# Attention values with their denominators in one TensorE pass, divided in token order

**Trace summary.** How to read it: one execution, slowest core, us unless ns; L and a number is a source line. 1 busy time by engine, 2 the same in 40 slices (tenths; PEclk the granted TensorE clock), 3 DMA queues, 4 the chain that set the end, 5 groups by cost and what they waited for, 6 DMA issues and landing times. The chain is left out here.

```text
span 705.5 us, 18971 instructions
## 1 busy us (share of the span) xinstructions
PE 616.1 (87%) x7284; PEld 468.0 (66%) x7284; DVE 438.8 (62%) x1433; ACT 410.8 (58%) x508; POOL 243.2 (34%) x165
## 2 busy tenths in 40 slices
PE   0456487699999998999999999999999989899994
PEld 0243375378768876778678876787678756676663
DVE  0254446466687776877587848686777766455434
ACT  0544232478647954595459745885379547955660
POOL 6164120135324531353225422354145322322331
PEclk9999556899999999999999999999999999999998
DMA  7501000100010101000100110010100010000000
GB/s 192 158 24 34 21 18 24 40 3 27 14 43 4 42 9 47 3 18 26 38 18 4 41 29 27 4 41 17 39 4 18 10 30 4 17 2 1 2 16 16
DMA packets 30311, 19.80 MB, mean 28 GB/s; under 512 B 4616, under 2 KB 28920, under 8 KB 30232
## 3 DMA queue, kind: packets, MB, share of 16 engines
q1 hardware_dynamic: 22952, 13.39, 6.9%
q10 hardware_dynamic: 6992, 4.81, 2.3%
q0 software_dynamic: 288, 0.42, 0.3%
HBM read 8.85 MB, written 2.10 MB: 16 GB/s over the span
## 5 line engine op out<-in xcount | busy, mean ns | idle before, releaser
L588 ACT ACTIVATE g<-ps,b 128x512 f32<-128x512 f32 x256 | 168.0, 686 | 147.6 <-PE ps L825 145.6
L436 POOL TENSOR_TENSOR gl<-g,gh 128x1024 f16<-128x1024 f32 x64 | 136.4, 2132 | 256.1 <-ACT gh L579 256.1
L1140 DVE SCALAR_TENSOR_TENSOR acc<-ps,cw,acc 128x128 f32<-128x128 f32 x448 | 126.1, 344 | 110.0 <-PE ps L845 67.1
L845 PEld LDWEIGHTS ps<-w,g 128*128 128x128 f32 x1024 | 123.9, 194 | 17.7 <-issue 9.4
L845 PE MATMUL ps<-w,g 128*128 128x128 f32 x1024 | 127.4, 278 | 2.8 <-DVE acc L1140 2.4
L823 PE MATMUL ps<-x2h,w1h 128*128 128x512 f16 x256 | 99.0, 387 | 3.5 <-ACT g L588 3.1
L841 PE MATMUL ps<-w2h,gh 128*128 128x128 f16 x512 | 92.8, 224 | 8.1 <-POOL gl L436 4.2
L824 PE MATMUL ps<-x2l,w1h 128*128 128x512 f16 x256 | 98.2, 383 | 0.0
L825 PE MATMUL ps<-x2h,w1l 128*128 128x512 f16 x256 | 98.0, 383 | 0.0
L843 PE MATMUL ps<-w2h,gl 128*128 128x128 f16 x512 | 92.8, 224 | 0.0
L842 PE MATMUL ps<-w2l,gh 128*128 128x128 f16 x512 | 92.7, 224 | 0.0
(11 more groups left out here) (158 smaller groups left out, 916.2 us busy)
## 6 DMA issues: line engine op xcount, KB each, us to landing
q_rep<-qx SPq DMA_DIRECT2D x96, 32.0 KB
x<-in_x SPq DMA_DIRECT2D x8, 256.0 KB, 2.9
w_stage<-in_L_ffn_w ACTq DMA_DIRECT2D x1, 2048.0 KB, 17.8
q_swap<-q SPq DMA_DIRECT2D x16, 128.0 KB, 2.1
out<-fin SPq DMA_DIRECT2D x8, 256.0 KB, 2.2
k_rep<-kx SPq DMA_DIRECT2D x96, 19.2 KB
cx<-in_ctx SPq DMA_DIRECT2D x8, 154.0 KB
g<-in_L_ffn_w ACTq DMA_DIRECT2D x2, 512.0 KB, 11.6
```

What stands on the lines that cost most here:

```text
L436: pool.tensor_tensor(gl[:, j % SPLIT_RING, :, :], g32[:, e % RING, :, :], gh[:, j % SPLIT_RING, :, :], ALU.subtract).then_inc(s["lo"], 1)
L588: act.activation(g32[:, e % RING, h, :], bH[:, h, :], ACT.Gelu, bias=b1[:, e, h:h + 1], scale=1.0 / WS).then_inc(s["gelu"], 1)
L845: m = pe.matmul(o, g32[:, e % RING, h, tok], w2[:, j, h, :], start=(h == 0), stop=(h == HALF - 1))
L1140: m = dve.scalar_tensor_tensor(out=(acc_all if e == E - 1 else acc)[:, b, :], in0=bY[:, b * P:(b + 1) * P], scalar=cw[:, b, e:e + 1], in1= ...
```

**Starting point.**

| | before |
|---|---|
| time, median of 3 runs | 708.83 us (708.82 to 710.72) |
| profiled execution, its own time | 707.27 us |
| its span | 705.5 us |
| TensorE matmul busy | 616.1 us (87%) |
| VectorE busy | 438.8 us (62%) |
| ScalarE busy | 410.8 us (58%) |
| GpSimd busy | 243.2 us (34%) |
| mean granted TensorE clock | 0.945 |

**Reference program.**

```python
# x: (32, 128, 128), ctx: (32, 77, 128)
x = layernorm(x + linear_attention(x))
...
Q, K, V = heads(x @ Wq + bq), heads(ctx @ Wk + bk), heads(ctx @ Wv + bv)   # 16 heads of 8
attn = softmax(einsum('bhqd,bhkd->bhqk', Q, K) / sqrt(8))
out = einsum('bhqk,bhkd->bhqd', attn, V)
x = layernorm(x + out @ Wo + bo)
...
# experts: h = gelu(x @ w1[e] + b1[e]); acc += (h @ w2[e] + b2[e]) * combine[:, e]
x = layernorm(x + acc)
```

**Patch.** Each head gets 16 columns of the weights in the values matmul: its eight value channels, one column of ones, and seven that are zero. One matmul for each of 16 heads, where there were 16 for the values and 16 for the denominators, leaves values and denominator on neighbouring rows, two halves of eight heads each. ScalarE copies two sequences of that out of the accumulators (u), TensorE transposes the four 128x128 blocks to token order, and VectorE takes the reciprocal of one denominator for each token and head and multiplies. After both pairs, TensorE transposes the four blocks back and ScalarE copies them (ao_t) for the output projection. The places of nearly all steps are given anew, those of the lead-in and of the preparation of the weights too (the EARLY tables, HIGH_W, LOW_W and SCALE_W).

```diff
-PE_AT = dict(x_t=1, q=4, kv01=6, kv23=10, k_mean=14, kv=28, den=31, out=32, cx_t=41, v1=45, x1_t=53, k=52,
-             q_x=60, scores=(6, 8, 9, 10, 12, 15, 15, 16), max_t=17, scores_t=(24, 31, 33, 39), values=(33, 37,
-             42, 43), wo=47, x2_t=63, logits=0, c_t=58, b2=63, first=1, next=0, second=0)
-ACT_AT = dict(x_t=2, q=3, kv23=12, cx_t=44, x1_t=58, k=48, q_x=60, max_t=19, scores_t=(25, 31, 36, 37), x2_t=62,
-              weights=0, c_t=59, gelu=0, high=1)
-DVE_AT = dict(q=2, kv01=8, kv23=9, k_rot=20, k_mean=18, kv=27, den=30, out=32, norm1=35, norm2=43, x1=44, v1=46,
-              k=59, q_x=61, scores=(8, 8, 8, 9, 11, 13, 13, 13), max=15, pairs=(37, 43), wo=47, x2=50, x2_t=62,
-              logits=0, weights=2, cw=11, b2=63, combine=0, finish=32, q_sin=19, sums=22)
-POOL_AT = dict(x_beta=33, k_rot=21, q_rot=26, res=30, norm1=32, norm2=43, x1=37, x2=52, finish=28, low=3)
+PE_AT = dict(x_t=1, q=4, kv01=6, kv23=9, k_mean=13, kv=28, den=33, out=33, cx_t=42, v1=44, x1_t=50, k=45,
+             q_x=60, scores=(8, 8, 10, 12, 12, 14, 15, 16), max_t=17, scores_t=(24, 28, 34, 40), values=(36, 37,
+             41, 42), wo=49, x2_t=63, logits=0, c_t=53, b2=62, first=3, next=0, second=0, u_t=(41, 44), ao_t=45)
+ACT_AT = dict(x_t=0, q=2, kv23=12, cx_t=42, x1_t=51, k=50, q_x=58, max_t=17, scores_t=(27, 31, 37, 39), x2_t=63,
+              weights=2, c_t=58, gelu=1, high=3, u=(38, 42), ao_t=48)
+DVE_AT = dict(q=3, kv01=6, kv23=10, k_rot=23, k_mean=22, kv=28, den=34, out=34, norm1=36, norm2=39, x1=47,
+              v1=42, k=49, q_x=60, scores=(7, 7, 9, 12, 12, 13, 15, 15), max=16, pairs=(40, 42), wo=52, x2=59,
+              x2_t=63, logits=1, weights=3, cw=12, b2=62, combine=0, finish=44, q_sin=23, sums=18)
+POOL_AT = dict(x_beta=25, k_rot=18, q_rot=20, res=34, norm1=34, norm2=37, x1=37, x2=48, finish=38, low=1)
+
...
-HIGH_W = (0, 10, 16, 33, 49, 55)
-LOW_W = (0, 18, 20, 39, 54, 60)
-SCALE_W = (0, 63)
+HIGH_W = (3, 10, 10, 35, 53, 58)
+LOW_W = (6, 11, 23, 45, 54, 56)
+SCALE_W = (18, 38)
...
-        v_pad = sb("v_pad", [CTX, B * BLK, 4 * 5 * HD])
-        ones_pad = sb("ones_pad", [CTX, 1, 4 * 5 * HD])
+        v_pad = sb("v_pad", [CTX, B * HEADS // 2, 6 * HD])
...
-        rden = sb("rden", [P, 2, 2 * P])
+        u = sb("u", [P, B, 2, P])
+        rden = sb("rden", [P, 2, 2 * HEADS])
+        ao = sb("ao", [P, B, P])
...
+        def of_heads(ap):
+
+            return ap.rearrange("p m (j d) -> p m j d", d=HD)[:, :, 0::4, :]
...
-            pool.memset(ones_pad[:, :, :], 0.0).then_inc(s["i_v1"], 1)
-            pool.wait_ge(s["i_v1"], 2)
-            pool.memset(diagonal(ones_pad[:, :, :]), 1.0).then_inc(s["i_v1"], 1)
+            pool.wait_ge(s["i_v1"], 1)
+            pool.memset(v_pad[:, :, HD::4 * HD], 1.0).then_inc(s["i_v1"], 1)
...
+                for pair in range(2):
+                    if p == at["u"][pair]:
+
+                        since(act, "av_p", 2 * (2 * g + pair + 1))
+                        since(act, "u_tp", 2 * (g - 1) + pair + 1)
+                        act.copy(u[:, 2 * pair:2 * pair + 2, :, :].rearrange("p b r n -> p (b r n)"), bE).then_inc(s["u"], 1)
+                if p == at["ao_t"]:
+                    since(act, "ao_tp", g + 1)
+                    since(act, "wo_p", g)
+                    act.copy(ao_t[:, :], bA).then_inc(s["ao_tc"], 1)
...
-                    since(pe, "ao", 2 * (a - 1))
+                    since(pe, "u", 2 * (a - 1))
...
+                for pair in range(2):
+                    if p == at["u_t"][pair]:
+
+                        since(pe, "u", 2 * g + pair + 1)
+                        since(pe, "prob", B * (g + 1))
+                        for n in range(4):
+                            m = pe.transpose((bA, bB)[pair][:, n * P:(n + 1) * P], u[:, 2 * pair + n // 2, n % 2, :], ident)
+                        m.then_inc(s["u_tp"], 1)
+                if p == at["ao_t"]:
+
+                    since(pe, "ao", 2 * (g + 1))
+                    for b in range(B):
+                        m = pe.transpose(bA[:, b * P:(b + 1) * P], ao[:, b, :], ident)
+                    m.then_inc(s["ao_tp"], 1)
                 if p == at["wo"]:
-                    since(pe, "ao", 2 * (g + 1))
+                    since(pe, "ao_tc", g + 1)
...
-                    since(pe, "ao", 2 * g + 1)
-                for what in range(2):
-                    to = (2 * what + b % 2) * P
-                    for r in range(4):
-                        for i in range(BLK):
-                            c = (4 * r + i) * P
-                            lhs = (v_pad[:, B * b + i, r * M:(r + 1) * M], ones_pad[:, 0, r * M:(r + 1) * M])[what]
-                            m = pe.matmul(bE[M * i:M * (i + 1), to:to + P], lhs, prob[:, b % 2, c:c + P],
-                                          start=(r == 0), stop=(r == 3))
+                    since(pe, "u", 2 * g + 1)
+                for half in range(2):
+                    to = (2 * (b % 2) + half) * P
+                    for j in range(2):
+                        for strip in range(4):
+                            head = 8 * half + 2 * strip + j
+                            c = (4 * (head % 4) + head // 4) * P
+                            lhs = v_pad[:, HEADS // 2 * b + head // 2, 2 * HD * j:2 * HD * (j + 2)]
+                            m = pe.matmul(bE[32 * strip:32 * (strip + 1), to:to + P], lhs, prob[:, b % 2, c:c + P],
+                                          start=(j == 0), stop=(j == 1))
...
-                    dve.tensor_tensor(diagonal(v_pad[:, :, :]), bD[0:CTX, :].rearrange("p (n r d) -> p n r d", r=4, d=HD),
-                                      bv[0:CTX, :, :].rearrange("p b (i r d) -> p (b i) r d", r=4, d=HD), ALU.add).then_inc(s["v1"], 1)
+                    dve.tensor_tensor(of_heads(v_pad[:, :, :]), bD[0:CTX, :].rearrange("p (m j d) -> p m j d", j=2, d=HD),
+                                      bv[0:CTX, :, :].rearrange("p b (m j d) -> p (b m) j d", j=2, d=HD), ALU.add).then_inc(s["v1"], 1)
...
-                since(dve, "av_p", 2 * (n + 1))
+                heads = (bA, bB)[pair].rearrange("p (h d) -> p h d", d=2 * HD)
+                since(dve, "u_tp", n + 1)
                 since(dve, "ao", n - 1)
-                dve.reciprocal(rden[:, pair, :], bE[:, 2 * P:4 * P]).then_inc(s["rden"], 1)
+                dve.reciprocal(rden[:, pair, :], heads[:, :, HD]).then_inc(s["rden"], 1)
                 since(dve, "rden", n + 1)
-                since(dve, "wo_p", g)
-                dve.tensor_tensor(ao_t[:, 2 * pair * P:2 * (pair + 1) * P], bE[:, 0:2 * P], rden[:, pair, :], ALU.mult).then_inc(s["ao"], 1)
+                since(dve, "ao_tp", g)
+                dve.tensor_tensor(ao[:, 2 * pair:2 * pair + 2, :].rearrange("p b (h d) -> p (b h) d", d=HD), heads[:, :, 0:HD],
+                                  rden[:, pair, :].rearrange("p (h a) -> p h a", a=1).broadcast_to([P, 2 * HEADS, HD]),
+                                  ALU.mult).then_inc(s["ao"], 1)
```

More of the change, by code:

```diff
@@ L89 @@
-DVE_AT = dict(q=2, kv01=8, kv23=9, k_rot=20, k_mean=18, kv=27, den=30, out=32, norm1=35, norm2=43, x1=44, v1=46,
-              k=59, q_x=61, scores=(8, 8, 8, 9, 11, 13, 13, 13), max=15, pairs=(37, 43), wo=47, x2=50, x2_t=62,
-              logits=0, weights=2, cw=11, b2=63, combine=0, finish=32, q_sin=19, sums=22)
-POOL_AT = dict(x_beta=33, k_rot=21, q_rot=26, res=30, norm1=32, norm2=43, x1=37, x2=52, finish=28, low=3)
-PE_EARLY = dict(x_t=0, q=0, kv01=0, kv23=0, k_mean=4, kv=10, den=18, out=28, cx_t=47, v1=51, x1_t=63, k=59,
-                q_x=63, scores=(8, 9, 9, 9, 9, 9, 9, 10), max_t=11, scores_t=(13, 30, 36, 41), values=(35, 41,
-                44, 46), wo=52, x2_t=63)
@@ new lines @@
+DVE_AT = dict(q=3, kv01=6, kv23=10, k_rot=23, k_mean=22, kv=28, den=34, out=34, norm1=36, norm2=39, x1=47,
+              v1=42, k=49, q_x=60, scores=(7, 7, 9, 12, 12, 13, 15, 15), max=16, pairs=(40, 42), wo=52, x2=59,
+              x2_t=63, logits=1, weights=3, cw=12, b2=62, combine=0, finish=44, q_sin=23, sums=18)
+POOL_AT = dict(x_beta=25, k_rot=18, q_rot=20, res=34, norm1=34, norm2=37, x1=37, x2=48, finish=38, low=1)
+PE_EARLY = dict(x_t=0, q=0, kv01=0, kv23=0, k_mean=5, kv=11, den=14, out=18, cx_t=49, v1=54, x1_t=59, k=58,
+                q_x=61, scores=(2, 2, 2, 2, 2, 2, 2, 2), max_t=6, scores_t=(14, 20, 39, 42), values=(36, 42, 44,
+                48), wo=56, x2_t=59, u_t=(53, 53), ao_t=56)
@@ new lines @@
+ACT_EARLY = dict(x_t=0, q=0, kv23=0, cx_t=38, x1_t=58, k=40, q_x=63, max_t=0, scores_t=(9, 17, 17, 22), x2_t=58,
+                 u=(20, 23), ao_t=39)
+DVE_EARLY = dict(q=0, kv01=0, kv23=0, k_rot=1, k_mean=15, kv=26, den=30, out=36, norm1=37, norm2=40, x1=55,
+                 v1=46, k=50, q_x=63, scores=(2, 2, 2, 2, 2, 2, 4, 11), max=13, pairs=(42, 42), wo=49, x2=56,
+                 x2_t=62, q_sin=28)
+POOL_EARLY = dict(x_beta=17, k_rot=0, q_rot=9, res=18, norm1=24, norm2=39, x1=56, x2=56)
@@ L245, in build @@
```

(15 more changed lines are left out.)

**Estimate beforehand.** TensorE was taken to bound the kernel where the change acts, busy 79.4 of 80 us. 708.8 less 17 us net off TensorE in seven groups and 2 us in the lead-in gave 690 us, between 679 and 702.

**Outcome.** Change in run time: -2.9%.

The changed kernel takes 689.65 us (median of 4 runs, 685.97 to 690.59), the kernel before 709.12 us in the same comparison. The ratio is 0.971, with a 95% interval of 0.967 to 0.975. The profiled execution after took 690.59 us, the longest of its four, with a span of 688.8 us; the one before had 705.5 us. So the two profiles lie 16.7 us apart, the medians 19.5, and 2.8 us of the gain can't be located in the traces.

What follows compares the result with a forecast made beforehand.

Steps and rivals of the forecast that it cites:

- 17 us into the turns: Seven groups between 160 and 640 us: about 29.9 us of values matmuls go, 12.6 us of transposes come, net 17 us off TensorE.
- 2 us into the lead-in: First group, at a lower granted clock: fewer matmuls help, two more hand-overs stand in its chain; 1 to 2 us gained.
- half of the values matmuls left TensorE: Seven groups: 16 values matmuls per sequence, not 32; of 30.1 + 29.6 us busy, about 29.9 us go.
- What leaves TensorE should leave the time almost whole: Overlapped groups: TensorE busy 79.4 of 80 us, so removed work shortens the time if shorter work still covers the waits.
- the two new hand-overs: Lead-in, first group's chain: two more hand-overs offset the fewer matmuls, leaving a gain of 1 to 2 us.
- Neither VectorE nor ScalarE bounds the stage, so I count nothing: Seven groups: VectorE loses some 20 us of reciprocals, ScalarE gains 12 us of copies; both counted as nothing.
- The redrawn places I price at zero: New places of the steps: zero, with several us of doubt, most of it in the lead-in, where TensorE is often idle.
- The strongest way to the other side: Transposes wait behind ScalarE's exponential and copy, 2.5 us in half of 24 hand-overs: 30 us against 19, 720 us; slower 0.07.

**Why the prediction came out right, and where its sum was wrong.**

The forecast was 690 us and the measured time is 689.65 us. The direction and the engine were right, but that the number fits this well is luck, because the sum was made of the wrong parts: it put 17 us into the turns and 2 us into the lead-in. Of the 16.7 us between the two profiled spans, 8.6 are in the lead-in, 6.6 in the turns and 1.5 in the last stretch. Two errors of about 10 us and 7 us went against each other, and the last stretch, which the sum did not have, brought 1.5.

**The main cause, as forecast: half of the values matmuls left TensorE.** With the values matmuls of the new kernel issued twice and nothing else changed, the time rose by 31.1 us, to 720.7 us. That one pass is the largest single term; the transposes and the new waits pay part of it back. It needs the redrawn order: with the same pass left out of the old kernel alone, 17.5 us came off.

**The price of a matmul was its busy time, and should have been its step.** The prediction took 59.7 us of busy time for 56 blocks of 32, 1.07 us each. In the timeline the next block starts after 0.88 us in a turn, and in the lead-in after 1.7. Seven turns at four blocks of 0.88 us and four lead-in blocks of 1.7 us make 31.4 us, against 31.1 measured with the values issued twice; in one turn the same edit added 3.5 us, where steps give 3.52 and busy time 4.28. The same holds for transposes: 0.45 us for four, not 0.60. By steps the net per turn is 3.5 - 1.35 = 2.15 us, and not 2.46.

**"What leaves TensorE should leave the time almost whole" failed in the turns.** In the loop's first turn, which runs at full clock, 71.9 us became 71.5. Of the 2.15 us, about 0.85 came back as idle time, for VectorE's denominator (0.5 us) and ScalarE's gelu behind it (0.6 us). The other 0.9 us or so is TensorE's own busy time, which fell by 1.25 us only. Taken from start to start in both traces, values and transposes do save 2.06 us there (values 7.48 to 4.05, transposes 1.37); but matmuls whose number did not change take 0.74 us more on balance, those of the experts and of the linear attention 1.4 more and others 0.7 less. A step is longer where one kind of matmul gives way to another: from the last of an expert's first matmuls to the next of its kind it is 0.22 us, and to a scores block 0.31. The new order has other neighbours; that this is the reason was not tested. With the loop written out, where nothing else disturbs the turns, the difference is 0.5 us per turn. Moving the denominator earlier took the first wait away and left the time at 690.2 us, because the gelu then ended last.

**The lead-in was mis-sized, 8.6 us and not 2.** There the four dropped blocks stand on the chain at 1.7 us each: issuing the values twice made the lead-in 7.6 us longer, and leaving the ones pass out of the old kernel made it 5.2 us shorter. The prediction also counted the two new hand-overs against it, and forgot that they take two reciprocals of 1.76 us out of the same chain. With a reciprocal of that length put back, the lead-in was 4.9 us longer; the two are 3.5 of it at most, and TensorE's clock also stood at 0.50 for the last 8.3 us there.

**"Neither VectorE nor ScalarE bounds the stage, so I count nothing" failed for VectorE.** The same long reciprocal cost 12.6 us in all, half-clock stretches that came with it included, though VectorE is busy for 60% of the span. An engine with idle time still stands on the path in the places where the next step of the chain is due.

**"The redrawn places I price at zero" failed, in a way that no single number repairs.** With the new computation at the old places, and my own slots for the new steps, the kernel took 708.6 us, as before; with the old computation at the new places 740.7 us. With only the lead-in's places taken back it took 694.4 us, so those are worth 4.8 us to the new computation; given alone to the old one they were worth 2.8 us, and its lead-in ended at 118.0 us as before. With the ones pass dropped from the old kernel, at its places, only 17.5 of the 31 us came off, and TensorE idled 4.1 us per turn. The 1.5 us of the last stretch are the places' too: it takes 67.1 to 67.3 us with the new places in the turns, under either computation, and 68.7 to 69.0 us with the old ones. The places hide the waits of one particular set of steps, and a change of the steps opens others.

**The strongest way to the other side**, TensorE stopped in transposes that stand behind ScalarE's exponentials and the copy, did not come. The forecast gave slower a chance of 0.07. Something near it came at other places: with the new steps put into the old tables TensorE waited 4.2 us per turn and the gain was gone. But there the transposes back waited for VectorE's divided values (1.5 us), it was a scores matmul that waited for the exponentials (1.2 us), and the transposes behind the copy waited once in the whole run, 1.0 us in the lead-in.

What stays open: why steps of unchanged matmuls grew by 0.74 us per turn, why the jumps back cost nothing in some of these kernels, and how the copies that ScalarE gained share in its later gelu. The parts were measured one at a time, and they don't add: 31.1 off for the pass and 12.6 for the reciprocal, against 12 to 19 for the transposes, leave 25 to 32 us, more than the 19.5 measured.

**What to carry to other kernels.**

Price pipelined matmuls by the step from one start to the next, and not by busy time: here that gave 31.4 us where 31.1 were measured, and 3.52 where one turn grew by 3.5. Where a fixed order of places hides waits, removed work may pay little before the order is drawn anew (17.5 us here, and 31 with the new order), so test a change of form together with its places and cross the two before judging either. Look at the lead-in as a stage of its own: with one group in flight, every step of the chain counts there, also those of engines that are half idle in the turns.

**What the runs showed of the hardware.**

The jump back of a loop can cost more than the wait that shows. Around the turn's boundary of the kernel before, TensorE waits 2.15 us ahead of the first matmul of the next turn ("issue": for nothing that the profile shows), and then the granted clock is 0.57 over the next stretch:
```profile
270.25 0.29 PE L841 MATMUL ps<-w2h,gh 128*128 128x128 f16 x1 [2.15 <-issue]
```
```profile
270.00:274.00 4.00, 3.75 (x45) 3.66 (x46) 0.47 (x4) 0.00 (x0) 0.00 (x0) 0.57 0.18 45
```
In that stretch TensorE ran at 1.2 GHz for part of the time, and matmuls that take 0.22 us took 0.31. The turn is 75.5 us where the one ahead of it was 71.9. With the loop written out on all engines the clock is 1.00 in all five of its turns, and 13 us come off the old kernel and 8 off the new one. The Trainium skill ("TensorE: Matmul & The Clock Gate", HAM oscillation — how this bites in real kernels) describes a loop in which TensorE waits once per round and starts each round at half clock; the trace agrees for this loop, with a wait for which it names no DMA.

The same jump can also cost nothing. With the ones pass left out of the kernel before, or the new computation put at the old places, the loop is still there, but TensorE goes on without a wait at the boundary, and the five turns of each are alike, 72.5 to 72.6 and 73.8 to 73.9 us, at a clock of 1.00. In both, TensorE waits over 4 us elsewhere in each turn; why the jump doesn't show there was not tested.

The same wait doesn't always bring the clock down. In the kernel after, TensorE waits 1.4 to 1.8 us at each of the four jumps; behind one of them, with 1.79 us, the clock stayed at 1.00 and the turn took 73.1 us, where the others took 74.3 to 74.5. In its first loop turn waits of 0.50 and 0.59 us, for the linear attention's denominator and for gelu, pass at a clock of 1.00, and with the transposes doubled a later turn had the same two waits and 0.57 over the 4 us behind them.

The granted clock isn't recorded everywhere in a profile. The lead-in of the kernel after reads 1.00, but its values matmuls take 421 ns from 80 to 100 us, as they did in the kernel before, at a recorded 0.50 from 91 to 108 us, and 272 ns in the turns. There a clock of 1.00 only means that no other is on record.
